# The last stage's first units moved into the attention's last unit, and its last two units taken one by one

### What does this kernel compute?

```python
h = relu(layernorm(x))
h1 = relu(layernorm(L_norm @ h @ Wc + bc, g1, be1))
x1 = h1 + h
q, k, v = x1 @ Wq, x1 @ Wk, x1 @ Wv                 # 4 heads of 32
attn = softmax(where(adj > 0, q @ k.T / sqrt(32), -1e9))
x2 = layernorm(x1 + (attn @ v) @ Wo + bo, g2, be2)
m = gelu(x2 @ W1 + b1) @ W2 + b2                    # hidden width 256
out = x + layernorm(x2 + m, g3, be3)
```

### What does the change do?

Three things are changed, all from the last unit of the attention on. First, `hidden` of units 0 and 1 is issued inside the last body, and `mlp_out` of 0 and 1 and `hidden` of 2 and 3 between the last steps of the attention; the lists of ScalarE, VectorE and GpSimd are reordered to suit, and the turn of the last x2 is put behind `mlp_out(6)`, where it stood behind `mlp_out(1)`. Second, the last two units are each a group of their own with four columns instead of a pair with eight; the last unit is finished in halves of two tiles, with its scale on VectorE, not GpSimd, and is stored in two pieces. Third, there are four output buffers instead of two. Two semaphores of the weights' preparation, early in the kernel, are also joined into one; that part, and the unchanged bodies of `hidden` and `mlp_out` that only move up in the file, are left out here.

```diff
-            res = sb("res", [P, 2, UT, D], F32, ctx)
+            res = sb("res", [P, RES_SLOTS, UT, D], F32, ctx)
...
             PAIRS = UNITS // 2
+            GROUPS = PAIRS + 1
+            LAST_X2 = 6
+            last_z = sem("last_z")
+            last_made = sem("last_made")
+            last_stored = sem("last_stored")
+
+            def group_of(unit):
+
+                return unit // 2 if unit < UNITS - 2 else unit - UNITS + 1 + PAIRS
+
+            def column_of(unit):
+                return unit % 2 * UT if unit < UNITS - 2 else 0
+
+            def columns(g):
+                return 2 * UT if g < PAIRS - 1 else UT
+
+            def last_unit(g):
+                return 2 * g + 1 if g < PAIRS - 1 else g + UNITS - 1 - PAIRS
...
-                    for unit in range(UNITS):
+                    for unit in range(UNITS - 1):
                         sp.wait_ge(res_made.sem, res_made.done(unit))
                         sp.dma_start(out[:, unit * UT:(unit + 1) * UT, :],
-                                     res[:, unit % 2, :, :]).then_inc(stored[unit % 2].sem, 16)
-                    for s in range(2):
-                        sp.wait_ge(stored[s].sem, stored[s].done(UNITS // 2 - 1))
+                                     res[:, unit % RES_SLOTS, :, :]).then_inc(stored[unit % RES_SLOTS].sem, 16)
+                    for half in range(2):
+                        tiles = slice(2 * half, 2 * half + 2)
+                        sp.wait_ge(last_made, 2 * half + 2)
+                        sp.dma_start(out[:, (UNITS - 1) * UT + 2 * half:(UNITS - 1) * UT + 2 * half + 2, :],
+                                     res[:, RES_SLOTS - 1, tiles, :]).then_inc(last_stored, 16)
...
                     walk(pool, body)
+                    make_late_sums(UNITS - 2)
                     rstd_of(1, UNITS - 1)
-                    make_late_sums(UNITS - 2)
 
                     def mlp_rstd(g):
-                        b = g % 2
+                        b, n = g % 2, columns(g)
                         pool.wait_ge(st3.sem, st3.done(g))
                         if g > 1:
-                            pool.wait_ge(z3_made.sem, z3_made.done(2 * g - 3))
-                        nc.gpsimd.tensor_tensor(ve3[:, b, :], mo3[:, b, VAR, :], eps[:, 0:2 * UT],
+                            pool.wait_ge(z3_made.sem, z3_made.done(last_unit(g - 2)))
...
+                    mlp_rstd(0)
                     make_x2(UNITS - 1)
-                    for g in range(PAIRS):
-                        if g > 0:
-                            mlp_scale(2 * g - 2)
+                    mlp_scale(0)
+                    mlp_rstd(1)
+                    mlp_scale(1)
+                    make_late_sums(UNITS - 1)
+                    for g in range(2, PAIRS - 1):
+                        mlp_scale(2 * g - 2)
                         mlp_rstd(g)
-                        if g > 0:
-                            mlp_scale(2 * g - 1)
-                        else:
-                            make_late_sums(UNITS - 1)
+                        mlp_scale(2 * g - 1)
+                    mlp_rstd(PAIRS - 1)
+                    mlp_scale(UNITS - 4)
+                    mlp_rstd(GROUPS - 1)
+                    mlp_scale(UNITS - 3)
                     mlp_scale(UNITS - 2)
-                    mlp_scale(UNITS - 1)
...
                     walk(act, body)
-                    exps(UNITS - 1, 3)
-                    turn_p(UNITS - 1, 2)
-                    normalise(1, UNITS - 2, y2, z2)
-                    turn_p(UNITS - 1, 3)
-                    turn_x2(UNITS - 2)
-                    turn_o(UNITS - 1)
...
                     def mlp_normalise(unit):
-                        b = unit // 2 % 2
-                        act.wait_ge(rs3_made.sem, rs3_made.done(unit // 2))
+                        b = group_of(unit) % 2
+                        act.wait_ge(rs3_made.sem, rs3_made.done(group_of(unit)))
                         for k in range(UT):
-                            n = unit % 2 * UT + k
+                            n = column_of(unit) + k
                             y = y3[:, unit % Y_SLOTS, k, :]
                             last = nc.scalar.activation(y, y, ACT.Identity, bias=nm3[:, b, n:n + 1],
                                                         scale=rs3[:, b, n:n + 1])
                         last.then_inc(z3_made.sem, 1)
 
-                    for g in range(PAIRS):
+                    exps(UNITS - 1, 3)
+                    turn_p(UNITS - 1, 2)
+                    gelu(0, 0)
+                    normalise(1, UNITS - 2, y2, z2)
+                    turn_p(UNITS - 1, 3)
+                    gelu(1, 1)
+                    turn_x2(UNITS - 2)
+                    turn_o(UNITS - 1)
+                    for g in range(1, PAIRS):
                         gelu(2 * g, 0)
                         gelu(2 * g + 1, 1)
-                        if g == 0:
+                        if g == 1:
                             normalise(1, UNITS - 1, y2, z2)
-                        else:
-                            if g == 1:
-                                turn_x2(UNITS - 1)
-                            mlp_normalise(2 * g - 2)
-                            mlp_normalise(2 * g - 1)
+                        if g == LAST_X2 // 2:
+                            turn_x2(UNITS - 1)
+                        mlp_normalise(2 * g - 2)
+                        mlp_normalise(2 * g - 1)
                     mlp_normalise(UNITS - 2)
-                    mlp_normalise(UNITS - 1)
+
+                    act.wait_ge(rs3_made.sem, rs3_made.done(GROUPS - 1))
+                    for k in range(UT):
+                        y = y3[:, (UNITS - 1) % Y_SLOTS, k, :]
+                        nc.scalar.activation(y, y, ACT.Identity, bias=nm3[:, (GROUPS - 1) % 2, k:k + 1],
+                                             scale=rs3[:, (GROUPS - 1) % 2, k:k + 1]).then_inc(last_z, 1)
...
-                    add_o(UNITS - 1, 1)
-                    moments_y2(UNITS - 1)
...
                     def stats_m(unit):
-                        g, half = divmod(unit, 2)
+                        g, n = group_of(unit), columns(group_of(unit))
                         dve.wait_ge(y3_out.sem, y3_out.done(unit))
                         for k in range(UT):
-                            last = nc.vector.bn_stats(bn3[:, g % 2, half * UT + k, :], y3[:, unit % Y_SLOTS, k, :])
-                        if half == 1:
+                            last = nc.vector.bn_stats(bn3[:, g % 2, column_of(unit) + k, :],
+                                                      y3[:, unit % Y_SLOTS, k, :])
+                        if unit == last_unit(g):
                             last.then_inc(st3.sem, 1)
                             dve.wait_ge(st3.sem, st3.done(g, 1))
                             dve.wait_ge(rs3_made.sem, rs3_made.done(g - 2))
-                            moments_of(dve, bn3[:, g % 2, :, :], mo3[:, g % 2, :, :], st3, g, 1)
+                            moments_of(dve, bn3[:, g % 2, 0:n, :], mo3[:, g % 2, :, 0:n], st3, g, 1)
 
                     for g in range(PAIRS):
                         add_m(2 * g)
-                        if g > 1:
+                        if 1 < g < PAIRS - 1:
                             result(2 * g - 4)
                         stats_m(2 * g)
+                        if g == 0:
+                            add_o(UNITS - 1, 1)
+                            moments_y2(UNITS - 1)
                         add_m(2 * g + 1)
                         stats_m(2 * g + 1)
+                        if g == PAIRS - 1:
+                            result(2 * g - 4)
                         if g > 1:
                             result(2 * g - 3)
-                    for unit in range(UNITS - 4, UNITS):
+                    for unit in range(UNITS - 4, UNITS - 1):
                         result(unit)
+
+                    dve.wait_ge(stored[RES_SLOTS - 1].sem, stored[RES_SLOTS - 1].done(UNITS // RES_SLOTS - 2))
+                    for half in range(2):
+                        tiles = slice(2 * half, 2 * half + 2)
+                        y = y3[:, (UNITS - 1) % Y_SLOTS, tiles, :]
+                        dve.wait_ge(last_z, 2 * half + 2)
+                        nc.vector.tensor_tensor(y, y, row(G3, 2), ALU.mult).then_inc(last_made, 1)
+                        dve.wait_ge(last_made, 2 * half + 1)
+                        nc.vector.tensor_tensor(res[:, RES_SLOTS - 1, tiles, :], y,
+                                                X[:, (UNITS - 1) * UT + 2 * half:(UNITS - 1) * UT + 2 * half + 2, :],
+                                                ALU.add).then_inc(last_made, 1)
...
+                        if not more:
+                            pe.wait_ge(exp_made.sem, exp_made.done(unit, 3))
+                            hidden(0, 0)
...
+                        if not more:
+                            pe.wait_ge(exp_made.sem, exp_made.done(unit, 4))
+                            hidden(1, 1)
...
```

(85 more changed lines are left out.)

### Where does the old version spend its time?

How to read it: one execution, slowest core, us unless ns; L and a number is a source line. 1 busy time by engine, 2 the same in 40 slices (tenths; PEclk the granted TensorE clock), 3 DMA queues, 4 the chain that set the end, 5 groups by cost and what they waited for, 6 DMA issues and landing times.

```text
span 831.2 us, 17737 instructions
## 1 busy us (share of the span) xinstructions
PE 755.7 (91%) x6105; PEld 545.1 (66%) x6105; DVE 661.1 (80%) x1558; ACT 624.9 (75%) x1246; POOL 322.6 (39%) x384
## 2 busy tenths in 40 slices
PE   4999997889999999976589999999999999978993
PEld 3999985644445444436367888888888888766662
DVE  6798876998888787877658888888888888873565
ACT  2687776997877777664478888888888888864765
POOL 5374871000000000006422555555555555543766
PEclk9999998999999999998789999999999999997997
DMA  9000000000000000001000000000000000000112
GB/s 330 13 2 2 1 1 0 1 1 0 1 1 1 1 0 1 1 0 58 1 1 2 2 2 1 0 0 0 0 0 0 0 0 0 1 2 2 39 73 93
DMA packets 5960, 13.16 MB, mean 16 GB/s; under 512 B 913, under 2 KB 2194, under 8 KB 5650
## 3 DMA queue, kind: packets, MB, share of 16 engines
q1 hardware_dynamic: 5906, 12.47, 4.2%
HBM read 8.28 MB, written 4.19 MB: 15 GB/s over the span
## 4 chain that ended last, share of the span: by engine, by line
PE 41%; POOL 4%; ACT 4%; DVE 3%; issue 2%; POOLq 0%; ACTq 0%; DVEq 0%
PE ps L1764 8%; PE ps L1775 7%; PE ps L1788 4%; PE ps L1699 3%; PE ps L1758 3%; PE ps L1712 3%; PE ps L1921 2%; PE ps L1737 2%; PE ps L1706 2%; PE ps L1730 2%; PE ps L1739 2%; PE ps L1742 2%; PE ps L1911 2%; ACT y L1426 1%; POOL rs L1256 1%
## 5 line engine op out<-in xcount | busy, mean ns | idle before, releaser
L884 PE MATMUL ps<-room,W 128*128 128x512 f16 (+2 forms) x546 | 119.8, 370 | 4.0 <-ACT go_l L930 3.8
L1338 ACT ACTIVATE prob<-ps,negmax 128x256 f32<-128x256 f32 x256 | 100.6, 485 | 4.6 <-DVE negmax L1490 3.7
L1166 POOL MEMSET V<- 128x16 f16 x4 | 0.4, 202 | 248.5 <-issue 248.5
L884 PEld LDWEIGHTS ps<-room,W 128*128 128x128 f16 x546 | 52.6, 98 | 66.1 <-ACT go_l L930 9.0
L1490 DVE TENSOR_REDUCE negmax<-ps 128x4 f32<-128x1024 f32 x64 | 78.3, 1223 | 11.9 <-PE ps L1764 11.3
L1498 DVE TENSOR_TENSOR probT<-ps,probT 128x512 f16<-128x512 f32 x128 | 82.1, 683 | 5.8 <-ACT probT L1347 5.4
L1347 ACT ACTIVATE probT<-ps 128x512 f16<-128x512 f32 x128 | 69.3, 595 | 10.8 <-PE ps L1775 10.7
L930 ACT ACTIVATE l_room<-ps,bias,gate_unscale 128x512 f32<-128x512 f32 (+2 forms) x82 | 62.3, 760 | 19.4 <-PE ps L884 16.6
L1775 PE MATMUL ps<-ident,prob 128*128 128x128 f32 x512 | 69.2, 279 | 6.2 <-ACT prob L1338 4.1
L884 PE MATMUL ps<-hhi_l,W 128*128 128x512 f16 (+2 forms) x256 | 68.6, 370 | 0.0
L998 DVE SCALAR_TENSOR_TENSOR go_l<-go_l,gg_l 128x512 f32<-128x512 f32 (+2 forms) x66 | 44.4, 673 | 29.7 <-ACT gg_l L939 29.4
(11 more groups left out here) (224 smaller groups left out, 2128.0 us busy)
## 6 DMA issues: line engine op xcount, KB each, us to landing
X<-in_x SPq DMA_DIRECT2D x8, 512.0 KB, 8.6
out<-res SPq DMA_DIRECT2D x16, 256.0 KB, 2.0
room<-in_Wih SPq DMA_DIRECT2D x1, 1024.0 KB, 12.1
room<-in_Whh SPq DMA_DIRECT2D x1, 1024.0 KB, 13.1
l_room<-in_rows SPq DMA_DIRECT2D x1, 576.0 KB, 3.6
adjT<-in_adjT SPq DMA_DIRECT2D x1, 256.0 KB, 2.7
adj_sb<-in_adj SPq DMA_DIRECT2D x1, 256.0 KB, 4.2
l_room<-in_W SPq DMA_DIRECT2D x2, 128.0 KB, 3.2
```

The source lines that it names most:

```text
L884: return nc.tensor.matmul(ps[:, 4 * L + g, 0:N], W[:, w, g * P:(g + 1) * P], v, start=start, stop=stop)
L1338: last = nc.scalar.activation(prob[:, s % 2, h, :], scores(s)[:, h, :], ACT.Exp, bias=negmax[:, s % 2, h:h + 1])
```

### How fast was the old version?

| | |
|---|---|
| median of three runs | 833.24 us |
| profiled execution, its own time | 832.98 us |
| its span in the trace | 831.2 us |
| TensorE matmul, busy | 755.7 us (91%) |
| VectorE, busy | 661.1 us (80%) |
| ScalarE, busy | 624.9 us (75%) |
| GpSimd, busy | 322.6 us (39%) |

### What happened to the run time?

The edit hardly moved the run time (-0.4%).

In twelve runs of each kernel on the same chips the changed kernel took 831.12 us (828.68 to 833.38) and the kernel before 835.67 us (831.38 to 836.23). The ratio of the two is 0.996, with a 95% interval of 0.9945 to 0.9975, so the change made the kernel about 0.4% faster, where 1% was forecast.

What follows compares the result with a forecast made beforehand. TensorE bounds up to 740 us, a chain over the other engines the attention's last unit, then TensorE the last stage. 833.2 less 6.7 (head) and 1.8 (tail) gives 824.7 us, range 821.0 to 828.5.

Steps and rivals of the forecast that it cites:

- Filling the idle time: Attention's end: hidden of units 0 and 1 wholly in TensorE's idle time, mlp_out(0) at about 750 us instead of 760.96.
- `mlp_out(2)` 9.5 us earlier: Start of the last stage: on TensorE alone mlp_out(2) would start near 759 us instead of 768.40, 9.5 us earlier.
- I expect a stall of TensorE there, and 6.5 to 7 us left once the stage is in step: Last stage, at mlp_out(4): its gelu stands behind normalising of units 15, 0 and 1; 6.5 to 7 us gain remains.
- the adverse case: Last stage: gaps stay, clock falls to 0.5, moved matmuls take twice as long, attention chain adds 1 to 2 us; 834 us.
- The tail, 1.5 to 2 us gained: After the last matmul: shorter work on the last unit, less its queueing behind unit 14's result, gains 1.5 to 2 us.
- The short power: Tail: the power on four columns takes 1.02 us where on eight it took 1.97.
- The 4.5 us that the last unit alone was to gain: Tail: gain of 4.5 us for the last unit alone, of which 1.5 to 2 was counted.
- The queue behind unit 14's result: Tail: the last unit's sums queue behind unit 14's result, which needs three GpSimd scales in a row; 1.5 to 2 us left.

### Why was the prediction wrong?

The forecast was 824.7 us (821.0 to 828.5), 8.5 us under the 833.24 known then. Measured were 831.12 us and a ratio of 0.996, a gain of about 3 us; on the traces, from a common mark ahead of the change to the span's end, it is 2.9 us (92.60 against 89.72). The mark is the start of `out_proj(14)`, at 738.60 us in the trace before and 737.28 in the one after. The direction was right, the size three times too large. Of the 5.6 us that are missing on the traces, one half is missing at the last matmul's end (3.9 us earlier, where 6.7 were forecast) and the other in the tail behind it (1.0 us longer, where it was to be 1.8 shorter).

**The main cause.** An early start of the last stage was not kept, because VectorE's list made unit 1 wait for the attention's last projection. The matmuls of the last stage did move into the idle time at the attention's end, and `mlp_out(2)` started 8.4 us earlier. But the last stage is a loop over four engines with fixed lists, and two units after its start it is no longer TensorE that sets it: `mlp_out(4)` needs a gelu that stands behind the normalising of unit 1, and unit 1's sum now stood on VectorE behind a sum that waits for the attention's last projection. From `mlp_out(1)` to `mlp_out(4)` the changed kernel takes 14.42 us, the kernel before 11.14. With only that order put right (and the two lists that hang on it) it took 11.41 us, and on the traces the kernel's end came 2.6 us earlier (828.0 us, a ratio of 0.9936 to the kernel before). The second cause lies in the tail, and is told below.

**Filling the idle time (right in the main).** I put `hidden` of units 0 and 1 wholly into TensorE's idle time and `mlp_out(0)` 11 us earlier. It came 11.2 us earlier. I also expected two extra gelus to delay the attention's last turned probabilities by about 1.2 us. They were ready 1.0 us later from the mark, but the last weighted sum came 1.1 us earlier all the same (750.00 to 747.59 us, less the 1.32 us between the marks), since it no longer stands behind the turn of x2, which waits for GpSimd.

**`mlp_out(2)` 9.5 us earlier (nearly right).** It was 8.4 us. `mlp_out(0)` ran at half clock behind 2.67 us of idle time and took 3.46 us where 1.95 is usual.

**"I expect a stall of TensorE there, and 6.5 to 7 us left once the stage is in step" (wrong).** This is the step that failed first. The stall was named at the right place, but what is left shrinks from there: 5.6 us at `mlp_out(4)`, 4.1 at `mlp_out(5)`, 3.1 at `mlp_out(8)` and `mlp_out(12)`, 3.9 at the last matmul's end. Three terms were missing or too small:

- The idle time itself, 3.3 us by the longer distance above. I had looked for 2.5 to 3.
- The clock, 1.5 us. Behind the stall `mlp_out(4)` ran at 1.2 GHz and the distance to `mlp_out(5)` was 5.11 us where it had been 3.61. The granted clock was 0.54 over those matmuls. I had put a fallen clock only into the adverse case. With spare matmuls in the gap it ran at full clock, and 1.6 us were seen to come back.
- Another 1 us between `mlp_out(5)` and `mlp_out(8)`. ScalarE waits 3.25 us for the last x2's turn, which TensorE now issues behind `mlp_out(6)`. With ScalarE's copy put behind the normalising the end came 0.5 us earlier.

They do not simply add up. With only the gelus of units 4 and 5 moved ahead of the normalising of 0 and 1, `mlp_out(4)` was 3 us earlier and the end 0.4 us: the wait came back on VectorE, whose list asks for unit 0's result ahead of the next moments, and the 2.20 us of idle time that it made ahead of `mlp_out(8)` brought the low clock back, for another 1.7 us. A start won on one engine of such a loop reaches the end only when all lists in it agree with it.

**The tail, 1.5 to 2 us gained (wrong, in sign).** From the last matmul's end to the span's end it took 14.85 us instead of 13.82. The short power did take 1.01 to 1.33 us instead of 1.97, and four tiles 1.65 instead of eight 3.19. But VectorE's sums of two inputs in SBUF waited for GpSimd three times: 1.22 and 1.23 us instead of 0.17 in the moments of units 14 and 15, and 2.33 instead of 1.3 for the two results ahead of the last unit. The third costs the chain only about 0.4 us, as the second of the two results needs the very scale of GpSimd that held up the first (it ended at 822.10 us, the result started at 822.57). In the kernel before, the same sums in the tail took 0.16 to 0.19 us. With the old tail under the new head the tail was 14.66 us, with one such wait of 1.05 us. So the new tail is worth nothing that one trace each can show (minus 0.17 us). An estimate from these rows: without its waits (1.05, 1.06 and 0.4 us) the new tail would be 12.3 us and the old one, without its 0.88, 13.8. The difference is close to the 1.5 to 2 us which the forecast counted for the shorter work, so the term that failed is the one it put at nothing, the meetings of VectorE and GpSimd. No run takes them away, so this share is argued from the traces. (The 4.5 us that the last unit alone was to gain had no working: the rows give 0.95 for the power, 1.6 for ScalarE and 1.61 for the scale, 4.2 in all.) The queue behind unit 14's result, on which I had blamed the rest, was not the limit; with unit 15 ahead of it the tail grew to 15.24 us.

The Trainium skill, SBUF — State Buffer, section "Who interferes with whom", states that a VectorE instruction with two SBUF inputs contends with a GpSimd one that reads SBUF, and that the pair of ports is "an exclusive lock". By the Trainium skill, the same page, section "SBUF: two separate sides", whoever of the two starts first gets it for the whole instruction. By that rule small sums that start just behind a GpSimd scale wait for its whole length, and the traces agree: 1.22 us beside a scale of 1.26 us that began 0.06 us ahead. The forecast priced both engines' work by their rows and not by where they meet.

**The base.** 833.24 us was the median of three runs; with nine more it is 835.67. Both kernels' times lie at three levels: 831.4 to 831.7, 833.2 to 833.7 and 835.6 to 836.2 before, and 828.7 to 829.0, 830.8 to 831.5 and 833.2 to 833.4 after. Seven of the twelve runs before lie at the highest level and three of those after, so the medians lie 4.6 us apart. Level for level the change gives about 2.5 us, near the trace's 2.9. What sets the level is not known.

### What carries over to other kernels?

In a stage where every engine has a fixed list, find for each unit which earlier unit its start hangs on (here the first `mlp_out` of a pair on the one three units back, by way of VectorE, GpSimd and ScalarE), and carry an early start along that chain; TensorE's own list says only how early the first link is. Whatever is moved ahead of an old instruction in a list brings its wait with it, so a sum that waits for late work goes behind the ones that are ready. Before VectorE's small operations are put close to GpSimd's large ones, look whether they would start together: each such meeting held a sum for about 1 us here. And look at the idle time that a new order leaves on TensorE, as 2.2 to 2.9 us of it brought the low clock, for about 1.6 us each time, in two of the kernels above.

### What did the runs show of the hardware?

- VectorE's small instructions stall whole behind GpSimd's, one after the other: 1.25, 1.20 and 1.12 us for three instructions of about 0.17 us within 3.7 us. One of them was a `TENSOR_SCALAR` with a single tensor as input, so it is not two inputs alone that bring it about. `BATCH_NORM_STATS2` (0.87 us for four) and sums with a PSUM input (0.69 us) kept their times beside GpSimd's large instructions.
- In the changed kernel TensorE's next group ran at 1.2 GHz after idle times of 2.67 and 2.85 us. With the gelus of 4 and 5 moved ahead, 2.20 us of idle time were enough: the granted clock fell to 0.5 some 1.5 us into the group behind them. With VectorE taking unit 1 early, 2.61 us of idle time ahead of `mlp_out(8)` were followed by a group at full clock (2.05 us). So the length of the idle time alone does not decide it.
- The same unchanged code reached the second layer between 374.63 and 378.46 us in the eight traces, which is more than the change is worth. A mark right ahead of the change brought traces of like kernels together within 0.05 us.
